# Turning the neighbour sums of 40 positions with a transposing DMA instead of TensorE, in a two-layer graph convolution

**Trace summary.** One profiled execution on the slowest core, in us unless ns is written; L12 is line 12 of the kernel. 1 busy time (PEld: TensorE's weight loads), 2 busy tenths in 40 slices (PEclk: granted clock), 3 DMA queues, 4 the chain that ended last, 5 costly groups with the idle time before them and its releaser, 6 DMA issues.

```text
span 503.6 us, 19945 instructions
## 1 busy us (share of the span) xinstructions
PE 485.2 (96%) x8042; PEld 457.8 (91%) x8042; DVE 422.7 (84%) x1081; ACT 248.5 (49%) x701; POOL 142.1 (28%) x380
## 2 busy tenths in 40 slices
PE   4789999999999999999999999999999999999996
PEld 4668887888888898999999999999999999999995
DVE  6979999999999959877777777777888888888884
ACT  1379999999999975433333333332211111111111
POOL 3522423333426400433333333332111111111110
PEclk8999999999999999999999999999999999999999
DMA  2329213020202000000000000000000200020010
GB/s 69 93 56 150 71 24 80 23 76 20 71 11 59 3 2 8 3 3 3 3 3 2 4 3 3 2 3 3 4 1 3 46 1 3 3 45 1 3 29 20
DMA packets 26488, 12.69 MB, mean 25 GB/s; under 512 B 22720, under 2 KB 25072, under 8 KB 26397
## 3 DMA queue, kind: packets, MB, share of 16 engines
q1 hardware_dynamic: 25423, 9.35, 8.9%
q0 software_dynamic: 672, 2.01, 1.5%
q10 hardware_dynamic: 302, 0.06, 0.1%
HBM read 6.28 MB, written 4.19 MB: 21 GB/s over the span
## 4 chain that ended last, share of the span: by engine, by line
PE 91%; DVE 2%; DMA 2%; ACT 2%; issue 1%; SPq 0%; POOL 0%; DVEq 0%; ACTq 0%; POOLq 0%
PE diff L1090 34%; PE slab L1004 21%; PE iota_bank L1090 17%; PE diff L986 10%; PE diff L1055 2%; ACT hots L1141 1%; PE turn_t L1033 1%; DMA los<-in_dst_dram 1%; PE diff L1051 1%; PE slab L1033 1%; PE diff L1064 1%; PE slab L1090 1%; PE diff L1087 1%; DMA late<-in_dst_dram,begin_i 1%; PE iota_bank L1064 1%
## 5 line engine op out<-in xcount | busy, mean ns | idle before, releaser
L725 DVE TENSOR_TENSOR los<-mixed,iota_bank 128x5120 bf16<-128x5120 bf16 x49 | 137.8, 2817 | 7.5 <-PE slab L1004 6.3
L1004 PEld LDWEIGHTS slab<-hots,los 128*128 128x128 bf16 x2352 | 120.8, 98 | 13.3 <-issue 0.3
L1004 PE MATMUL slab<-hots,los 128*128 128x98 fp8e5 x2352 | 126.6, 209 | 0.0
L1141 ACT ACTIVATE hots<-diff 128x784 f16<-128x784 f32 x147 | 118.6, 852 | 5.5 <-PE diff L986 5.4
L1090 PE MATMUL diff<-late,mixed 128*128 128x128 f16 x1567 | 101.3, 219 | 0.0
L1090 PEld LDWEIGHTS diff<-late,mixed 128*128 128x128 fp8e4 x1567 | 95.8, 98 | 0.5
L1090 PE MATMUL diff<-los,mixed 128*128 128x129 f16 x1470 | 95.7, 220 | 0.0
L600 POOL TENSOR_TENSOR work<-work,h 128x64 f32<-128x64 f32 x97 | 31.1, 321 | 223.9 <-DVE work L859 223.9
L1090 PEld LDWEIGHTS diff<-los,mixed 128*128 128x128 fp8e4 x1470 | 89.3, 98 | 0.3
L986 PE MATMUL diff<-select,mixed 80*128 80x392 f16 x294 | 66.6, 330 | 5.0 <-ACT hots L1141 3.9
L1149 ACT ACTIVATE words<-slab 128x441 uint16<-128x441 f32 x98 | 60.1, 614 | 6.9 <-PE slab L1004 5.5
(11 more groups left out here) (194 smaller groups left out, 539.4 us busy)
## 6 DMA issues: line engine op xcount, KB each, us to landing
x_sb<-in_x_dram SPq DMA_DIRECT2D x4, 384.0 KB
rows_table<-rows SPq DMA_DIRECT2D x6, 252.0 KB, 2.6
mixed<-rows_table SPq DMA_DIRECT2D x18, 84.0 KB, 2.9
out_dram<-x_sb SPq DMA_DIRECT2D x8, 128.0 KB
los<-in_dst_dram SPq DMA_DIRECT2D x1, 750.0 KB
p_table<-p_rows_sb SPq DMA_DIRECT2D x24, 28.0 KB
p_table<-p_rows_sb SPq DMA_DIRECT2D x24, 7.0 KB
out_dram<-x_sb SPq DMA_DIRECT2D x4, 80.0 KB
```

Source lines behind the costliest of these rows:

```text
L725: nc.vector.tensor_tensor(out=los[:, b % LOS_RING].rearrange("e s (v t) -> e s v t", t=2), in0=key, in1=val, op=ALU.is_equal).then_inc(los ...
L1004: ins = nc.tensor.matmul(to, los[:, u // 2 % LOS_RING, u % 2 * ULOWS + low], pairs, start=(step == 0), stop=(step == USTEPS - 1), skip_gro ...
L1141: nc.scalar.activation(bass.AP(to.tensor, to.offset, [to.ap[0], [step, 2], [STEPS * BLOCKS, 8], [1, BLOCKS]]), diff[m % 2][:, :, 0:HALF].r ...
```

**Timings so far.**

| What | Before |
|---|---|
| median time | 503.44 us |
| profiled execution, its own time | 505.44 us |
| span of its profile | 503.6 us |
| granted TensorE clock, mean | 0.991 |
| TensorE (PE) busy | 485.2 us, 96% |
| VectorE (DVE) busy | 422.7 us, 84% |
| ScalarE (ACT) busy | 248.5 us, 49% |
| GpSimd (POOL) busy | 142.1 us, 28% |
| TensorE's share of the chain that ended last | 91% |

**Task.**

```python
h = jnp.maximum(_layernorm(x, axis=-1), 0.0)

def _ngcf_conv(x, W1, W2, src, dst, n_nodes):
    ones = jnp.ones(src.shape[0], dtype=x.dtype)
    deg_out = jnp.clip(jax.ops.segment_sum(ones, src, num_segments=n_nodes), 1.0)
    deg_in = jnp.clip(jax.ops.segment_sum(ones, dst, num_segments=n_nodes), 1.0)
    norm = jax.lax.rsqrt(deg_out[src] * deg_in[dst])
    msg = (x[src] @ W1 + x[src] * x[dst] @ W2) * norm[:, None]
    agg = jax.ops.segment_sum(msg, dst, num_segments=n_nodes)
    return x @ W1 + agg

g = jax.nn.relu(_ngcf_conv(h, W1_1, W2_1, src, dst, 6250))
return x + _ngcf_conv(g, W1_2, W2_2, src, dst, 6250)
```

**Patch.** In positions 6 to 45 the pair is not transposed by TensorE. ScalarE writes its high fp16 half into a new buffer `split` in SBUF, VectorE the low half beside it, and one transposing DMA on the sync queue writes both, turned, to where the small products read them. The small products of position n stand behind number 45 of the large products in position n + 2, where they stood behind number 43 in position n + 1, and VectorE, ScalarE and GpSimd finish the block a position later. A DMA is issued when the one before it has landed. Positions 0 to 5 and 46 to 48, and the second layer, keep the path of before; most of their waits are only counted anew.

```diff
+    split = [mixed[:, 2 * Q * 64 + 1024 + 256 * i:2 * Q * 64 + 1280 + 256 * i].bitcast(FP16) for i in range(2)]
...
+    FIRST_BY_DMA, LAST_BY_DMA = 6, BLOCKS - 4
+
+    def by_dma(n):
+        return FIRST_BY_DMA <= n <= LAST_BY_DMA
+
+    def dma_turned(n):
+        return max(0, min(n, LAST_BY_DMA) - FIRST_BY_DMA + 1)
+
+    def pe_turned(n):
+        return n + 1 - dma_turned(n)
+
+    def finished_beside(n):
+
+        if n <= FIRST_BY_DMA or n > LAST_BY_DMA + 2:
+            return (n - 1,)
+        if n == FIRST_BY_DMA + 1:
+            return ()
+        return (n - 2,) if n < LAST_BY_DMA + 2 else (n - 2, n - 1)
...
         def _(sp):
...
+            for n in range(FIRST_BY_DMA, LAST_BY_DMA + 1):
+                sp.wait_ge(low_saved, dma_turned(n))
+                sp.wait_ge(z_ready, n - 1)
+                if dma_turned(n) > 1:
+                    sp.wait_ge(sums_turned, 16 * (dma_turned(n) - 1))
+                sp.dma_start_transpose(halves_t[n % 2], split[n % 2]).then_inc(sums_turned, 16)
...
         def _(dve):
...
             def low_turned(n):
                 a = n % 2
-                dve.wait_ge(t_hi_saved, n + 1)
+                if by_dma(n):
+                    dve.wait_ge(high_saved, dma_turned(n))
+                    nc.vector.tensor_tensor(out=split[a][:, 128:256], in0=pair[a].rearrange("p k f -> p (k f)"),
+                                            in1=split[a][:, 0:128], op=ALU.subtract).then_inc(low_saved, 1)
+                    return
+                dve.wait_ge(t_hi_saved, pe_turned(n))
...
             for n in range(TOGETHER + 1, POSITIONS + 1):
-                finish(n - 1)
+                for m in finished_beside(n):
+                    finish(m)
...
             def weigh(n):
                 a = n % 2
-                if n < BLOCKS:
-                    pe.wait_ge(t_lo_saved, n + 1)
+                if by_dma(n):
+                    pe.wait_ge(sums_turned, 16 * dma_turned(n))
+                elif n < BLOCKS:
+                    pe.wait_ge(t_lo_saved, pe_turned(n))
...
                 turns, weighs = TURNS.get(n, {EARLY: n - 1}), WEIGHS.get(n, {LATE: n - 1})
+                if n not in TURNS:
+                    if by_dma(n - 1):
+                        turns, weighs = {}, {}
+                    if by_dma(n - 2):
+                        weighs = {LATE - 3: n - 2, **weighs} if weighs else {LATE + 2: n - 2}
...
+            def save_high(n):
+                act.wait_ge(pair_ready, n + 1)
+                act.wait_ge(product_ready, n + 1)
+                if by_dma(n - 2):
+                    act.wait_ge(sums_turned, 16 * dma_turned(n - 2))
+                nc.scalar.activation(split[n % 2][:, 0:128], pair[n % 2].rearrange("p k f -> p (k f)"),
+                                     ACT.Copy).then_inc(high_saved, 1)
...
-                save_t(n - 1)
+                if not by_dma(n - 1):
+                    save_t(n - 1)
...
                 if n < BLOCKS:
-                    save_layer(n - 1)
+                    for m in finished_beside(n):
+                        save_layer(m)
+                if by_dma(n):
+                    save_high(n)
```

More of the change, by code:

```diff
@@ L317, in fast_path @@
     t_saved = sem("t_saved")
+    high_saved = sem("high_saved")
+    low_saved = sem("low_saved")
+    sums_turned = sem("sums_turned")
     rdi_ready = sem("rdi_ready")
@@ L593, in product @@
                 pool.wait_ge(s_ready, n + 1)
-                if n >= 2:
-                    pool.wait_ge(t_ready, n - 1)
+                if by_dma(n - 2):
+                    pool.wait_ge(low_saved, dma_turned(n - 2))
+                elif n >= 2:
+                    pool.wait_ge(t_ready, pe_turned(n - 2))
                 if n < BLOCKS:
@@ L623, in _ @@
                 if 4 <= n < BLOCKS:
-                    low_part(n - 1)
+                    for m in finished_beside(n):
+                        low_part(m)
         @block.vector
@@ L856, in sums @@
                 if n >= 2:
-                    dve.wait_ge(t_ready, n - 1)
+                    if not by_dma(n - 2):
+                        dve.wait_ge(t_ready, pe_turned(n - 2))
                     dve.wait_ge(product_ready, n - 1)
@@ L1028, in turn_pair @@
                 if n >= 2:
-                    pe.wait_ge(t_hi_saved, min(n - 1, BLOCKS))
-                    pe.wait_ge(t_lo_saved, min(n - 1, BLOCKS))
+                    pe.wait_ge(t_hi_saved, pe_turned(min(n - 2, BLOCKS - 1)))
+                    pe.wait_ge(t_lo_saved, pe_turned(min(n - 2, BLOCKS - 1)))
                 if n - 2 >= BLOCKS:
@@ L1191, in save_t @@
             def save_t(n):
-                act.wait_ge(t_ready, n + 1)
+                act.wait_ge(t_ready, pe_turned(n))
                 if n >= 2:
```

**Estimate beforehand.** TensorE was taken to bound the changed positions; removing a 0.11 us transposition slot from 40 of them gains 4.4 us if the DMA stays hidden. Predicted 499.1 us, range 498.2 to 503.0.

**Effect.** Change in run time: -0.3%.

The changed kernel takes 502.24 us, the median of 20 runs, where the kernel before takes 503.74 us beside it. The ratio is 0.997, with a 95% interval of 0.9958 to 0.9981: 1.5 us, or 0.3%, faster. The forecast was 4.4 us.

What follows compares the result with a forecast made beforehand.

Steps and rivals of the forecast that it cites:

- TensorE bounds the stretch, and a transposition costs it 0.11 to 0.12 us: In 40 first-layer positions TensorE sets the 3.09 us; without the transposition's slot 2.98 us, gaining 4.4 us.
- The added copy, subtraction and DMA stay off the path in a usual position, and each finds its place: Added work on ScalarE, VectorE and the sync queue stays hidden; VectorE has room left for the shorter position.
- Slack is 0.5 us: With T the end of a position's sums, the DMA lands at T + 5.1, before the small products at T + 5.67.
- The strongest way to the other side: SBUF-to-SBUF DMAs of 3.5 us go one behind another, 0.4 us longer 40 times: 520 us; chance of slower 0.15.

**Why the prediction was wrong.**

The forecast was 499.1 us from 498.2 to 503.0, 4.4 us faster than 503.44. The measured 502.24 us lie inside that range, but only 1.5 us below the kernel before measured beside it: the side was right, the size of the gain off by a factor of three.

**TensorE bounds the stretch, and a transposition costs it 0.11 to 0.12 us.** Right. The positions without a late DMA fell from 3.09 to 2.97 us. With the DMAs running and TensorE not made to wait for them, the kernel took 499.43 us, 4.4 us below the kernel before, as forecast; in its trace the changed stretch is 4.79 us shorter, 40 times 0.12 us.

**The added copy, subtraction and DMA stay off the path in a usual position, and each finds its place.** Right. The small products with the weights were due 5.67 us after the end of a position's sums by the forecast. In the trace they are due 2.97 us after the set before; a DMA that lands within 3.4 us of its issue is in time for that. A usual DMA landed after 2.3 us, with 1.1 us to spare.

**"Slack is 0.5 us" by a DMA of 2.6 us, so the DMA stays hidden.** This is the step that failed. It compared the slack with the median of landings that ranged from 2.4 to 4.2 us, and put the term for those that land later than the slack at nothing. By the forecast's own figures a landing after 4.2 us misses its slot by 1.0 us; one in six of 40 DMAs, as among the six of before, would be some 7 us, a rough estimate, but not nothing. Forty DMAs, each waited for at a fixed place in TensorE's order, pay for every one that passes the slack, and nothing is given back by those that land early, since TensorE is the bound. The term that was left out is the sum of these overshoots. It measured 3.4 us, as the stretch took 136.44 us with the wait and 133.07 us without it: 4.8 us gained, 3.4 us lost, 1.4 us left.

**Why they land late.** The main cause of the missing 3 us is that TensorE's instructions are fetched by DMA packets of 16 KB, and that a DMA whose transfer meets such a fetch lands late, by up to 1.8 us here. A fetch ran during the transfer of each of the twelve DMAs that landed after 2.8 to 4.0 us, and of none of the others, which landed after 2.3 to 2.5 us. With 44 instead of 106 TensorE instructions a position (matmuls and weight loads), the fetches in the stretch fell from 18 to 8 and the landings above 3 us from eleven to five. A plain DMA in place of the transposing one landed after 1.8 us in the median, and after 2.9 to 3.6 us when it met a fetch: that was within the slack but once, and the kernel took 499.2 us. With the small products five large products earlier, 0.29 us less slack, the kernel took 506.56 us, slower than without the change at all (503.86 us). Which fetches meet a DMA depends on the two rhythms, 7.2 us or so from fetch to fetch and 2.97 us from DMA to DMA.

The trace of the kernel before had the cause in it already. Of its six transposing DMAs, five met no fetch and landed after 2.4 to 2.7 us; the one that landed after 4.2 us is the only one with a fetch, which ran 1.9 to 3.1 us after the issue. Its DMA view, from 153.0 to 157.3 us:

```profile
q8 instruction: 1, 0.02, 1.8%
...
mixed<-p_table SPq DMA_TRANSPOSE x1, 4.2
```

The Trainium skill, in "Runtime: NRT & Kernel Launch", section "Instruction fetch mechanics", says that instructions are refilled in blocks of 16 KiB through a DMA queue of the sequencer, and that this is mostly hidden. The trace agrees on the size, 64 packets of 16 KB; the refill stayed hidden for TensorE's own stream, 2.97 us in each position without a late DMA, but not for the DMAs of others. The Trainium skill, in "DMA: Bandwidth & Descriptors", section "Queues, rings and completion order", says that a DMA engine finishes a whole packet of one queue before it turns to another. This fits a late DMA of the kernel after, of which the last two of 288 packets ended 0.02 us after the fetch's packet, a microsecond after the rest. The trace doesn't name the DMA engine of a packet, so that they shared one is inferred from such times.

**The strongest way to the other side, DMAs of 3.5 us setting the position at 520 us.** Single DMAs did take that long; 28 of the 40 took 2.3 to 2.5 us, so they never set the pace of the stretch.

**What to carry to other kernels.**

When a short DMA with a fixed consumer time replaces work on the bounding engine, size the slack by the latest landing in the trace, not by the median; here 3.4 us of slack were ample for 2.3 us and still cost 3 us in 40 positions. This kernel's 16,004 TensorE instructions came as a megabyte of DMA packets, and 12 of 40 short DMAs met one. In the trace, look for packets of kind "instruction" next to each late landing. By the landings of these traces, 4.3 us at the latest, a slack of 4.3 us should keep the whole gain; this is an estimate that was not tried. With 0.29 us less slack all of it was lost.

**What the runs showed of the hardware that was not expected.**

- A 16 KB instruction packet took 0.9 to 1.6 us, and a 64 KB DMA that met one in its transfer landed 0.5 to 2.0 us late. In the late DMA of the kernel after that was issued at 217.2 the transfer's 288 packets were through by 2.0 us after the issue but for the last two, which ended at 3.04 us, where the fetch's packet had ended at 3.02 us.
- In six of the twelve late DMAs exactly 18 of the 288 packets, a sixteenth, ran after the fetch's packet had ended, and in four only the last two. With the plain DMA it was 9 of 144, again a sixteenth, in all eight. It looks as if one of the 16 DMA engines had stood still for the fetch.
- The packets are only part of the lateness. The usual DMA lands 0.3 us after its last packet; the eleven that landed above 3 us did so 0.7 to 1.1 us after it. Why was not tried.
- A fetch that runs early in the issue on the sync queue can lengthen the issue instead. With fewer TensorE instructions, six fetches that began 0.4 to 0.7 us after the issue's start made it 1.7 to 2.5 us, where 1.17 us is usual, and each time it ended 0.4 us after the fetch's packet. In the kernel after, six that began 0.9 to 1.1 us after the start left the issue at 1.2 us and the transfer late. Why the issue waits was not tried.
- Some VectorE and GpSimd work became slower in the changed stretch. From 212 to 340 us, the kernel before has

```profile
L771 DVE TENSOR_SCALAR mixed<-words 128x400 int32<-128x400 int32 x82 | 27.1, 358 | 0.0
L606 POOL TENSOR_SCALAR spread<-stats,unscale 128x1 f32<-128x1 f32 x42 | 16.1, 384 | 0.0
L611 POOL TENSOR_TENSOR late<-work,late 128x64 f16<-128x64 f32 x42 | 12.5, 297 | 0.0
```

and the kernel after

```profile
L804 DVE TENSOR_SCALAR mixed<-words 128x400 int32<-128x400 int32 x84 | 30.5, 389 | 0.0
L638 POOL TENSOR_SCALAR spread<-stats,unscale 128x1 f32<-128x1 f32 x42 | 20.8, 496 | 0.0
L643 POOL TENSOR_TENSOR late<-work,late 128x64 f16<-128x64 f32 x42 | 17.4, 415 | 0.0
```

After the bar stand busy us and the mean ns of one: the same operations take 9%, 29% and 40% longer. With the plain DMA they are the same 388, 493 and 412 ns, so it isn't the transposition. In the timeline the first of the two GpSimd operations now runs beside VectorE's subtraction of the low half, which before overlapped only the end of the second; whether that slows them was not isolated. It cost nothing: with TensorE not waiting for the DMA the positions took 2.97 us all the same.
